# Attention output and expert weights: fewer splits, factors applied later

## The edit

For the first three groups the output is projected unnormalised, head by head, in plain fp32 from the unsplit weights; VectorE multiplies each head's result by its inverse sum as it adds it to the residual. The diagonal, the spread, the normalised output, its split and the split of the output weights are gone. The split of the shared expert's weights, in steps 6 to 11 of the last group until now, stands at single steps of the last three groups. The second norm subtracts only the mean ahead of the transposes; its factor goes into the gate's sigmoid, the shared expert's silu and product, and the experts' weights. These weights are split into high and low and spread by two fp32r matmuls for each four experts instead of one in fp32. The shared up-projection takes 352 columns instead of 384. The row sums of the last step move behind its values.

```diff
+SW_AT = {(1, 9): 0, (1, 10): 1, (1, 11): 8, (2, 9): 2, (2, 10): 3, (2, 11): 4,
+         (3, 1): 5, (3, 2): 6, (3, 3): 7, (3, 5): 9, (3, 7): 10}
+OUT_AT = 3
...
 # TensorE
-                def spread(g):
-                    pe.wait_ge(diag_done, g + 1)
-                    pe.matmul(ps_gr, ones[:, :], diag_inv, start=True, stop=True).then_inc(spread_mm, 1)
-                def project_out(g, heads=range(REP)):
-                    pe.wait_ge(on_low_done, g + 1)
-                    pe.wait_ge(on_done, len(HALVES) * (g + 1))
-                    pe.wait_ge(wo_low_done, REP * (g + 1))
-                    for h in heads:
-                        cols = slice(h * P, (h + 1) * P)
-                        pe.matmul(ps_gr, on_high[:, cols], wo_split[:, 0, h], start=(h == 0), stop=False)
-                        pe.matmul(ps_gr, on_high[:, cols], wo_split[:, 1, h], start=False, stop=False)
-                        mm = pe.matmul(ps_gr, on_low[:, cols], wo_split[:, 0, h], start=False, stop=(h == REP - 1))
+                def project_out(g, h):
+                    pe.wait_ge(wo_loaded[g % 2], 16 * (g // 2 + 1))
+                    pe.wait_ge(o_copied, g + 1)
+                    pe.wait_ge(inv_done, g + 1)
+                    if g or h:
+                        pe.wait_ge(x_added, REP * g + h)
+                    pe.matmul(ps_gr, oraw[:, h * P:(h + 1) * P], wos[:, g % 2, h], start=True, stop=True)\
+                        .then_inc(out_mm, 1)
...
-                        elif kt == 3:
-                            spread(g - 1)
-                        elif kt == 7:
-                            project_out(g - 1, range(REP if g < KVH - 1 else REP - 1))
-                project_out(KVH - 2, (REP - 1,))
+                        elif OUT_AT <= kt < OUT_AT + REP - (g == KVH - 1):
+                            project_out(g - 1, kt - OUT_AT)
+                last_sums()
+                project_out(KVH - 2, REP - 1)
...
-                    pe.wait_ge(diagw_done, j + 1)
-                    pe.matmul(ps_wb[j], ones[:, :], diag_w[:, j * 4:j * 4 + 4].rearrange("p e k -> p (e k)"),
-                              start=True, stop=True).then_inc(wb_mm, 1)
+                    pe.wait_ge(diag_high_done, j + 1)
+                    pe.matmul(ps_wb[j], minus[:, :], diag_high[:, four].rearrange("p e k -> p (e k)"),
+                              start=True, stop=False)
+                    pe.wait_ge(diag_low_done, 4 * (j + 1))
+                    pe.matmul(ps_wb[j], minus[:, :], diag_low[:, four].rearrange("p e k -> p (e k)"),
+                              start=False, stop=True).then_inc(wb_mm, 1)
 # ScalarE
-                        copy(wo_split[:, 0, kt - 1], wos[:, (g - 1) % 2, kt - 1]).then_inc(wo_high_done, 1)
...
-                        copy(on_high, on).then_inc(on_high_done, 1)
...
+                act.wait_ge(weight_split, 2)
+                for e in range(E):
+                    act.activation(diag_low[:, e], idt[:, :], ACT.Copy, scale=weight_low[:, e:e + 1]).then_inc(diag_low_done, 1)
 # GpSimd
-                    if 1 <= g < KVH - 1 and 1 <= kt <= REP:
-                        out_weights_low(pool, g - 1, kt - 1)
...
 # VectorE
+                def add_head(g, h):
+                    dve.wait_ge(out_mm, REP * g + h + 1)
+                    dve.wait_ge(inv_done, g + 1)
+                    if g or h:
+                        dve.wait_ge(x_added, REP * g + h)
+                    dve.scalar_tensor_tensor(out=xres[:, :], in0=ps_gr, scalar=inv[:, g % 2, h:h + 1], in1=xres[:, :],
+                                             op0=ALU.mult, op1=ALU.add).then_inc(x_added, 1)
...
+                    if g and OUT_AT < kt <= OUT_AT + REP - (g == KVH - 1):
+                        add_head(g - 1, kt - OUT_AT - 1)
...
-                    if g == KVH - 1 and 1 <= kt <= REP:
-                        out_weights_low(dve, g - 1, kt - 1)
...
-                        dve.reciprocal(inv[:, :], sums_of(ps_gr)).then_inc(inv_done, 1)
-                        dve.wait_ge(inv_done, g)
-                        diagonal(dve, diag_inv.rearrange("p (h k) -> p h k", h=REP), inv[:, :], REP)\
-                            .then_inc(diag_done, 1)
-                    if g and kt == 4:
-                        dve.wait_ge(spread_mm, g)
...
-                        for cols in HALVES:
-                            dve.tensor_tensor(on[:, cols], oraw[:, cols], ps_gr[:, cols], ALU.mult).then_inc(on_done, 1)
+                        dve.reciprocal(inv[:, (g - 1) % 2], sums_of(ps_gr)).then_inc(inv_done, 1)
...
                 for cols in HALVES:
-                    dve.wait_ge(rstd_done, XB + 1)
                     dve.wait_ge(mv_done, XB + 1)
-                    dve.tensor_scalar(xn2[:, cols], xres[:, cols], mv[:, XB, 0:1], rstd[:, XB:XB + 1],
-                                      ALU.subtract, ALU.mult).then_inc(xn_done, 1)
+                    dve.tensor_scalar(xc[:, cols], xres[:, cols], mv[:, XB, 0:1], None, ALU.subtract).then_inc(xn_done, 1)
```

More of the change, by code:

```diff
@@ L70 @@
 KEEP_WARM_COPY = 2
-SW_PIECES, SW_STEPS = 2 * DC + NF, 6
+SW_PIECES = 2 * DC + NF
+SW_AT = {(1, 9): 0, (1, 10): 1, (1, 11): 8, (2, 9): 2, (2, 10): 3, (2, 11): 4,
+         (3, 1): 5, (3, 2): 6, (3, 3): 7, (3, 5): 9, (3, 7): 10}
+SW_ORDER = [SW_AT[at] for at in sorted(SW_AT)]
+SW_AFTER = {n: -(-(n + 1) * FP // (2 * REP * P)) if n < 2 * DC else 0 for n in range(SW_PIECES)}
+assert sorted(SW_ORDER) == list(range(SW_PIECES))
+assert all(g >= SW_AFTER[n] for (g, kt), n in SW_AT.items())
+OUT_AT = 3
 HALVES = tuple(slice(j * D // 2, (j + 1) * D // 2) for j in range(2))
@@ L153, in build @@
         mtop = sb("mtop", [P, 2, REP])
-        inv = sb("inv", [P, REP])
+        inv = sb("inv", [P, 2, REP])
         score = sb("score", [P, E])
+        scaled = sb("scaled", [P, E])
         pick = sb("pick", [P, E])
-        above = sb("above", [P, E, E])
-        tied = sb("tied", [P, E, E])
         rank = sb("rank", [P, E])
         weight = sb("weight", [P, E])
+        weight_high = sb("weight_high", [P, E], F32R)
+        weight_low = sb("weight_low", [P, E])
         warm = sb("warm", [P, 1])
@@ L226, in build @@
         at += 512
[L227 to L230, removed]
+        sw2_high = [part(at + f * D, D, F32R) for f in range(2)]
+        at += 2 * D
         assert at == 6 * W
@@ L252, in build @@
         at += NF * D
-        on_high = part(at, REP * P, F32R)
-        at += REP * P
+        sw2_high.append(part(at, D, F32R))
+        at += D
         assert at <= WORK
         at = 0
-        xn2 = part(at, D)
+        xc = part(at, D)
         at += D
@@ L262, in build @@
         at += D
-        diag_w = part(at, E * P).rearrange("p (e k) -> p e k", e=E)
+        diag_high = part(at, E * P, F32R).rearrange("p (e k) -> p e k", e=E)
         at += E * P
+        diag_low = part(3 * RING * 512, E * P, F32R).rearrange("p (e k) -> p e k", e=E)
         sil = part(at, 2 * FP).rearrange("p (j k) -> p j k", j=2)
@@ L272, in build @@
         at += FP
+        above, tied = [part(at + a * E * E, E * E).rearrange("p (a b) -> p a b", a=E) for a in range(2)]
+        at += 2 * E * E
         assert at <= 3 * RING * 512
@@ L319, in build @@
         hs_turned, hs_high_done, hs_low_done = sem("hs_turned"), sem("hs_high_done"), sem("hs_low_done")
-        wo_high_done, wo_low_done = sem("wo_high_done"), sem("wo_low_done")
-        on_high_done, on_low_done = sem("on_high_done"), sem("on_low_done")
-        o_copied, on_done, wo_mm = sem("o_copied"), sem("on_done"), sem("wo_mm")
+        o_copied, out_mm = sem("o_copied"), sem("out_mm")
         x_added, xt_turned, xt_copied, gated, scored = (
             sem("x_added"), sem("xt_turned"), sem("xt_copied"), sem("gated"), sem("scored"))
-        picking, weighed, diagw_done, wb_mm = sem("picking"), sem("weighed"), sem("diagw_done"), sem("wb_mm")
+        scores_scaled, hs_padded = sem("scores_scaled"), sem("hs_padded")
+        picking, weighed, wb_mm = sem("picking"), sem("weighed"), sem("wb_mm")
+        weight_split, diag_high_done, diag_low_done = sem("weight_split"), sem("diag_high_done"), sem("diag_low_done")
         xe_done, up_mm, silu_done, h_done, down_mm, y_added = (
@@ L355, in sw_piece @@
                 return tuple(w[:, n // DC, n % DC] for w in (sws, sw_high, sw_low))
[L356 to L361, removed]
+            n -= 2 * DC
+            return sw2s[:, n], sw2_high[n], sw2_low[:, n]
         def sums_of(ps):
@@ L437, in _ @@
                 for g in range(2, KVH):
-                    sp.wait_ge(wo_low_done, REP * (g - 1))
+                    sp.wait_ge(out_mm, REP * (g - 1))
                     sp.dma_start(wos[:, g % 2], wo[g]).then_inc(wo_loaded[g % 2], 16)
@@ L583, in sums @@
                     if 0 < g < KVH - 1:
-                        pe.wait_ge(x_added, g)
+                        pe.wait_ge(x_added, REP * g)
                     for h in range(REP):
@@ L628, in project_out_last @@
```

(103 more changed lines are left out.)

19 lines of the change are left out of this document (3 added, 16 removed).

## What the kernel has to compute

```python
# x: (2, 512, 512); ctx: (2, 1024, 512); 16 query heads, 4 key/value heads (REP = 4 query heads to one), HD = 128
def attention(h, ctx):
    q = rope(rms_norm(heads(h @ Wq.T)))
    kv_in = concatenate([ctx, h], axis=1)                  # 1536 keys
    k, v = rope(rms_norm(heads(kv_in @ Wk.T))), heads(kv_in @ Wv.T)
    attn = softmax(q @ k.T * SCALE) @ v
    return attn.reshape(2, 512, 2048) @ Wo.T

def ffn(xt):                                               # HIDDEN 352, 8 experts, the top 2
    scores = sigmoid(xt @ gate_w.T)
    sel = top_k(scores + expert_bias, 2)
    routed_in = xt[tok] * score_of(tok, sel)               # the score scales the expert's input
    routed = silu(bf16(routed_in) @ w1.T) * (bf16(routed_in) @ w3.T) @ w2.T     # experts in bf16
    return silu(xt @ sw1.T) * (xt @ sw3.T) @ sw2.T + routed

x = x + attention(layernorm(x), ctx)
x = x + ffn(layernorm(x))
```

## Where the time went without the edit

| | |
|---|---|
| time, median of 3 | 272.71 us (272.28 to 273.39) |
| the profiled execution's own time | 273.4 us |
| span of the profiled core (core 2); all cores | 271.6 us; 263.8 to 271.6 us |
| busy: TensorE, VectorE, ScalarE, GpSimd | 247.7, 189.6, 149.6, 163.9 us |
| granted TensorE clock, core 2, 180 to 208 us | 0.88 (1.00 in the other stretches from 118 us on) |
| TensorE busy, 124 to 150, 150 to 180, 180 to 208, 208 to 235 us | 26.00, 28.50, 24.19, 23.74 us |
| the four groups' splitting of output weights: GpSimd, VectorE | 8 x 1390 ns, 4 x 1535 ns |
| the three diagonals of the inverse, VectorE | 3 x 3138 ns |
| splitting of the shared weights, VectorE | 8 x 1072 ns and 3 x 847 ns |

### Its profile

The page is one execution under the profiler, slowest core; times in us unless marked ns, Lnnn a source line. Parts: engine busy times, 40 slices in busy tenths (PEclk is TensorE's granted clock), DMA queues, the critical chain, the costliest instruction groups (busy, mean ns, idle before and its releaser), DMA issues. The chain is left out here.

```text
span 271.6 us, 3932 instructions; the slowest of 8 cores (263.8 to 271.6 us)
## 1 busy us (share of the span) xinstructions
PE 247.7 (91%) x1254; PEld 196.2 (72%) x1258; DVE 189.6 (70%) x290; ACT 149.6 (55%) x414; POOL 163.9 (60%) x167
## 2 busy tenths in 40 slices
PE   6599989986989999989999999957999987999995
PEld 4388778865868888868888678834887655788883
DVE  1579879757278865877766784697764999666652
ACT  4359674585675766565558644732438488322320
POOL 1068999956597998138767993794647946010000
PEclk9999999997999999999999999995999999999999
DMA  5899334071000000049996040089970999200001
GB/s 161 157 286 307 62 110 124 0 191 43 1 0 2 0 0 2 1 140 217 208 234 209 1 157 0 0 134 165 215 165 0 149 147 180 49 0 2 0 2 39
DMA packets 8451, 26.22 MB, mean 97 GB/s; under 512 B 1392, under 2 KB 2032, under 8 KB 6768
## 3 DMA queue, kind: packets, MB, share of 16 engines
q1 hardware_dynamic: 7280, 16.54, 21.2%
q0 software_dynamic: 1152, 9.44, 21.0%
HBM read 35.15 MB, written 0.26 MB: 130 GB/s over the span
## 5 line engine op out<-in xcount | busy, mean ns | idle before, releaser
L1070 POOL TENSOR_TENSOR work<-work_plain,work 128x512 fp32r<-128x512 f32 x48 | 65.6, 1373 | 33.1 <-ACT work L916 29.5
L1196 DVE TENSOR_REDUCE mx<-banks 128x1 f32<-128x512 f32 (+1 forms) x48 | 31.6, 685 | 22.9 <-PE banks L533 22.9
L913 ACT ACTIVATE work_plain<-banks 128x512 f32<-128x512 f32 x48 | 28.8, 601 | 29.5 <-PE banks L561 29.5
L465 PE MATMUL banks<-work 128*128 128x512 f32 x108 | 31.6, 415 | 1.2 <-ACT work L788 1.2
L471 PE MATMUL banks<-work 128*128 128x512 f32 x108 | 29.7, 396 | 0.0
L474 PE MATMUL banks<-work 128*128 128x512 f32 x108 | 29.2, 391 | 0.0
L916 ACT ACTIVATE work<-banks 128x512 fp32r<-128x512 f32 x48 | 28.7, 599 | 0.0
L1013 POOL TENSOR_TENSOR work_plain<-work_plain 128x512 f32<-128x512 f32 x16 | 24.2, 1515 | 3.3 <-ACT work_plain L849 1.6
L1258 DVE TENSOR_TENSOR banks<-banks,work_plain 128x512 f32<-128x512 f32 x35 | 24.1, 689 | 1.9 <-ACT work_plain L913 1.7
L465 PEld LDWEIGHTS banks<-work 128*128 128x128 f32 x108 | 20.7, 199 | 5.2 <-issue 1.4
L471 PEld LDWEIGHTS banks<-work 128*128 128x128 f32 x108 | 21.0, 194 | 4.7
(11 more groups left out here) (162 smaller groups left out, 571.0 us busy)
## 6 DMA issues: line engine op xcount, KB each, us to landing
kv<-in_wexp POOLq DMA_DIRECT2D x6, 1152.0 KB, 19.1
kv_plain<-in_wq SPq DMA_DIRECT2D x4, 1024.0 KB, 7.7
work_plain<-in_wo SPq DMA_DIRECT2D x4, 1024.0 KB, 10.9
work<-in_wexp POOLq DMA_DIRECT2D x2, 1152.0 KB, 23.1
q_plain<-in_ctxt SPq DMA_DIRECT2D x8, 256.0 KB, 3.7
work_plain<-in_sw SPq DMA_DIRECT2D x1, 1536.0 KB, 28.4
kv_plain<-in_wk SPq DMA_DIRECT2D x4, 256.0 KB, 5.6
kv_plain<-in_wv SPq DMA_DIRECT2D x4, 256.0 KB, 9.8
```

Of the source, the lines that this page charges most:

```text
L465: pe.matmul(ps, high[:, c], weights[:, 0, c], start=(c == 0), stop=False)
L913: act.activation(p[:, s % RING], ps_s[s % RING], ACT.Exp, scale=SCALE).then_inc(p_done, 1)
L1070: pool.tensor_tensor(pl[:, s % RING], p[:, s % RING], ph[:, s % RING].bitcast(F32), ALU.subtract)\
L1196: dve.tensor_reduce(mx[:, g % 2, heads[0]:heads[1], c:c + 1].rearrange("p h a -> p (h a)"), ps_m[max_bank(j)][:, 0:count * n].rearrange("p ...
```

## On the chip

Change in run time: -5.0%.

The changed kernel takes 259.16 us (median of 4; 258.64 to 259.80) against 272.94 us (median of 4; 272.28 to 273.39): ratio 0.950, 95% interval 0.946 to 0.954. All 8 cores became shorter: 250.6 to 257.8 us after, 263.8 to 271.6 us before.

A forecast was written before the change was run, and what follows sets the result against it. TensorE was taken to bound the loop of 48 steps. Gains of 6.5 us in the third group, 3 us over the loop and about 1 us behind it gave 10.5 us on core 2, cut to 8: 264.7 us, between 259.5 and 269.5.

The forecast's parts named there:

- the deduction for the other cores: Other cores, up to 270.2 us long, need not lose as much in the third group: 8 us kept of 10.5 us.
- the sum for core 2: All expected gains on core 2, in the loop and behind it, added up: 10.5 us.
- The main cause: Third group: the diagonal took 7.16 us beside GpSimd's subtractions and TensorE stood 3.71 us; this should go.
- The term for that group: Third group: TensorE's 3.71 us stall and about 2.8 us from its lower clock should both go, some 6.5 us.
- "3 us back": Over the loop: GpSimd relieved by 11 us and the shared weights' split moved out of the last group win 3 us.
- The two waits: Over the loop: TensorE's weight loads wait 7.8 us for GpSimd's low parts and 2.1 us for VectorE's sums.
- Behind the loop 1 us: After the loop little is won: 0.5 us from the spread, 0.3 us from narrower shared matmuls; counted as 1 us.
- the reciprocal root: Behind the loop: it leaves the chain, but warming matmuls end only 0.20 us before the transposes, so little is won.
- The 0.8 us: Behind the loop: 0.5 us from the spread's four half-as-long passes, which wait for ScalarE's scalings, and 0.3 us from narrower shared matmuls.
- The way to a slower end: Loop: heads waiting for a held VectorE subtraction in two groups, clock falling each time: 6.5 us more, 278 us; slower 0.09.

## Review

### Why the prediction was right in direction and too small

The time fell by 13.8 us, to 259.16; the forecast was 8 us, and 259.5 at the least. Of the 5.8 us between them 2.5 are the deduction for the other cores, and 3.3 are missing in the sum for core 2: 2.75 in what was taken back from GpSimd's relief and the moved split, 2.15 in the third group, 0.4 ahead of the first sums, less 2.0 behind the loop.

- **The main cause was named rightly.** VectorE's diagonal of the inverse sums, which reads only SBUF, was held for 7.16 us in the third group while GpSimd ran one subtraction after another, and TensorE waited for it. That group fell from 34.57 to 25.92 us on core 2. With GpSimd's four subtractions there left out of the kernel before, the diagonal took 0.69 us, the group 26.17 us on core 0 (34.33 before), and the kernel 264.8 us: 8 of the 13.8 us. With three expert loads merely issued later by GpSimd, so that it was 2.4 instead of 4.0 us behind its input at that place, the diagonal took 0.69 us as well and the kernel 265.2 us. That the diagonal was held because of GpSimd's row is shown; why being further behind makes the hold so long is open.
- **The deduction for other cores failed.** The sum on core 2 was 10.5 us, of which 8 were kept because cores up to 270.2 us long "need not lose as much there". All 8 cores before show the diagonal at 7.16 to 7.19 us, and a third group of 33.3 to 34.6 us; after, it is 25.9 us on each, and from the first sums to the end every core lost 12.2 to 13.4 us. The other cores' traces of the kernel before show the hold already.
- **The term for that group was 6.5 us (3.71 of stall, 2.8 of lower clock); it was worth 7.4 to 8.65.** Besides the stall, TensorE's weight loads there waited 2.4 us for GpSimd's low parts, which belong to the same row of subtractions; the prediction counted these waits in the 3 us that it took back elsewhere. With TensorE kept busy in the stall by matmuls for nothing the group fell by 1.9 us on core 2, less than the 2.8, but its clock was still 0.97; the clock's share alone stays open.
- **The "3 us back" from GpSimd's relief and the moved split, the term most mis-sized, was 5.75 us** (1.4 in the second group, 4.4 in the last). The last group was bound by VectorE, busy 21.20 of its 21.40 us. With the shared weights' split alone put back there in the kernel after, it took 21.04 instead of 17.02 us on core 0, though VectorE was busy only 14.69 us of it: what counts is how much of its work stands in the last steps. The two waits that the term was taken from, 9.9 us in all, name GpSimd and the last sums; that VectorE's work filled the last group they do not show. What made the second group shorter was not isolated; with GpSimd's subtractions put back into the kernel after it stayed at 26.5 us on cores 0 to 3.
- **Behind the loop 1 us was expected as a gain; 1 us was lost.** That the reciprocal root would bring almost nothing was right. The 0.8 us from the spread of the experts' weights and from narrower matmuls did not come: from the transposes to the first expert it is 7.97 instead of 7.98 us, and the loads of the spread wait 1.4 us for ScalarE's scaled diagonals. And a new wait was overlooked: the last group's output is copied only after the group before it has been projected from the same buffer, for which TensorE's matmuls stand 0.52 of the 0.88 us that this stretch became longer.
- **The way to a slower end, in which a held subtraction on VectorE stops the heads' projection, did not occur.** Each head waits for the addition of the one before, but TensorE is busy 25.92 of 25.92 us in the third group, and no instruction of VectorE is held as the diagonal was.

### What to carry to other kernels

When an instruction takes ten times as long in one place as in another, compare what the neighbouring engine did at that moment, on every core, before taking the loss as chance. That an engine runs without gaps does not say how far it is behind: set the end of each input beside the start of the instruction that reads it. Work that does not look slow (here three DMA issues of 0.55 us each) can put an engine further behind, and with it hold an instruction on another engine and through it TensorE. Work with slack is worth moving out of the stretch in which its engine sets the pace; and a buffer shared by two users at the end of a loop should be checked for a new wait.

### What the runs showed of the hardware

A VectorE instruction with both inputs in SBUF took 7.16 to 7.19 us in the third group of the kernel before, on all 8 cores, beside GpSimd subtractions that started 3.9 to 4.8 us after their inputs were ready. The same instruction took 0.69 us in the second group, where GpSimd was 2.4 us behind, and 1.56 us in the last, where it was 1.5 to 1.8 us behind, though GpSimd's subtractions followed one another without a gap in all three. The Trainium skill says on the page "SBUF — State Buffer", section "Who interferes with whom", that a VectorE instruction with two SBUF inputs contends with a GpSimd instruction that reads SBUF, and in "Summary: rules for kernel authors" that the second to issue blocks until the first finishes. The traces agree that one is held by the other: GpSimd's subtraction took 1.76 instead of 1.3 us where VectorE's instruction had started 0.07 us before it. But in the third group VectorE's hold did not end with the GpSimd instruction that was running: five more whole ones passed, so the measurement goes beyond the page.

After TensorE had stood 3.71 us in the third group its granted clock was 0.50 (1.2 GHz) from 185.0 to 191.2 us, although it was busy 6.04 of these 6.20 us; in the run with the shared split put back the clock was 0.56 over the 6.69 us behind a stand of 3.9 us. With matmuls for nothing in most of the stand, the clock was 1.00 in the 6 us behind it (182 to 188 us).
